# Eight experts written out, with all pass bounds read in the routing stage

## The chip, the core and the metric
The kernel runs on one core of one Trainium2 chip. Its five engines work side by side and meet only at semaphores: PE multiplies matrices (its weight loads, PEld, overlap the products), DVE and ACT do the elementwise work, POOL does part of it and issues the gathers and scatters, and SP issues most of the other DMAs. The metric is the device time of one execution, in microseconds (us), as the median of several runs.

## What is computed
The reference is a transformer layer on 2 x 2048 tokens of 256 channels. The first half is attention with 16 heads and relative positions, a residual and a layer norm. The second half, which the change touches, is a mixture of eight experts with two of them chosen for each token:

```python
probs = softmax(einsum('bsd,ed->bse', x, router_w))
token_probs, probs_idx = top_k(probs, 2)
# for each of the E = 8 experts, gates are the chosen probs, else 0
y = gelu(einsum('bsd,fd->bsf', x, wgw) + wgb, approximate=False)
h = y * (einsum('bsd,fd->bsf', x, w1w) + w1b)      # F = 1024
out = einsum('bsf,df->bsd', h, w2w) + w2b
acc = acc + out * g[..., None]
# then residual and layer norm
```

## The kernel before
The kernel has six stages, each a block of five instruction streams, one for each engine; a stage begins for all engines when all have ended the one before. They are projection, attention (by far the longest, to about 1904 us), norm, routing (`stage_route`, 1983 to 2102), experts (`stage_experts`, 2102 to 2754) and combine.

Routing computes for each token its two experts and, for each (token, expert) pair, a row (a slot) in a scratch tensor in which the rows of one expert lie together. POOL sends the tokens there with 64 indirect DMAs of 128 rows (L1207), and then waits until all have landed (`sent`). Meanwhile DVE writes the tile `bounds` (24 integers: for each expert the number of its first pass, of the end of its passes, and of the pass from which passes are short) and `starts` (the first row of each pass). ACT and DVE split expert 0's weights in f16 halves.

The expert stage works in passes. A long pass takes 256 rows of one expert (`BLK`), a short one 128. Within a pass there are eight steps `f`, of 128 of the 1024 hidden channels. PE computes gate and up products of a step (`gate_up`, L1326, 12 matmuls), ACT takes the gelu (L1379) with the bias of the step, DVE multiplies with the up half (L1453, tile `hid`), ACT and DVE split the result in two f16 halves (`hh`: L1384 the high one, L1458 the low one), and PE runs the down products two steps behind (`down_product`, L1338). At the end of a pass PE transposes the next rows (`turn_x`, L1315), ACT and DVE split them (`xh`: L1366, L1427), DVE adds the bias to the result (L1464) and SP stores it. PE's order is fixed: gate and up of steps 0, 1 and 2 (36 matmuls), then the down product of step 0, and so on. It therefore can't go beyond the 36 before DVE's first L1458.

How many passes an expert has is known only on the chip. The experts run in a loop over four pairs, written out twice in its body for the two weight buffers (`par`). At each expert every engine that works in passes reads the three bounds into registers (`value_load` in `span` and `blocks`, L1260 to L1268), and runs one loop over long passes and one over short ones. POOL has no passes. Once an expert begins, that is once the last down product of the expert before is done (`down`, L1405), it splits the next expert's weights: 24 casts (L1409) and 24 subtractions (L1414). For this it reads two bounds, ahead of its wait. ACT issues the loads of the weights two experts ahead (L1022, L1024). DVE copies the biases of the next expert into `bcur` (`load_biases`, L1431), since an address that depends on the loop's register serves the copy but no bias operand, and ACT waits for that copy (`biases`).

Of the kernel before, what the change touches and what calls it, by code (L numbers as in the profile page):

```python
# [33 lines left out]
P = 128  # L34
# [993 lines left out]
def stage_route(nc, d, g, w, x1, logits, gates, slots, bounds, starts):  # L1028
# [5 lines left out]
    with ExitStack() as ctx:  # L1034
# [38 lines left out]
        sent = sem("d_sent")  # L1073
        block = ctx.enter_context(nc.Block())

        @block.sync
        def _(sp):
            sp.dma_start(order[:, :, :].rearrange("p t e -> p (t e)"), d["c_order"]).then_inc(const_in, 16)
            sp.dma_start(before[:, :], d["c_before"]).then_inc(const_in, 16)
            sp.dma_start(count[:, :, :].rearrange("p t e -> p (t e)"), d["c_count"]).then_inc(const_in, 16)  # L1080

        @block.scalar
        def _(act):
# [8 lines left out]
            last.then_inc(w["high"], 1)  # L1092

        @block.tensor
        def _(pe):
            pe.wait_ge(hot, 1)
            rhs = both[:, :, :].rearrange("p t e -> p (t e)")
            nc.tensor.matmul(r_ps[:, 0, :], before[:, :], rhs, start=True, stop=True)
            nc.tensor.matmul(r_ps[:, 1, :], ones[:, :], rhs, start=True, stop=True).then_inc(counted, 1)

        @block.vector
        def _(dve):
# [80 lines left out]
            aside(V.tensor_copy(bounds[:, 2 * E:3 * E], whole[:, :]))  # L1183

# [26 lines left out]

def stage_experts(nc, d, g, w, bounds, starts):
# [4 lines left out]
    with ExitStack() as ctx:  # L1217
# [10 lines left out]
        bcur = sb("bcur", [P, 2, 2, FT], F32)  # L1228
# [25 lines left out]
        biases = sem("e_biases")  # L1254
# [5 lines left out]
        def span(eng, e):  # L1260
            lo = eng.value_load(bounds[0:1, bass.ds(e, 1)], min_val=0, max_val=NBLK - 2)
            hi = eng.value_load(bounds[0:1, bass.ds(e + E, 1)], min_val=2, max_val=NBLK)
            return lo, hi
# [11 lines left out]
        def _(sp):  # L1275
# [19 lines left out]
            sp.dma_start(b2[:, :, :].rearrange("p e n -> p (e n)"), d["b2"].to_broadcast([P, E * C])).then_inc(const_in, 16)  # L1295
            sp.wait_ge(x_turned, 1)
            load_x(BLK)
            with sp.Fori(0, E // 2) as pair:
                for par in range(2):
                    blocks(sp, pair * 2 + par, move)  # L1300
            _, total = span(sp, E - 1)
# [6 lines left out]
        def _(pe):  # L1308
# [35 lines left out]
            pe.wait_ge(const_in, 64)  # L1344
            turn_x(0)
            with pe.Fori(0, E // 2) as pair:
                for par in range(2):
                    pe.wait_ge(w_low, pair * 2 + (par + 1))
                    pe.sem_inc(passed, 1)

                    def multiply(blk, rows):
                        for f in range(FT):
                            gate_up(blk, f, par, rows)
                            if f >= 2:
                                down_product(blk, f - 2, par, rows)
                        turn_x(blk + 1)
                        down_product(blk, FT - 2, par, rows)
                        down_product(blk, FT - 1, par, rows)

                    blocks(pe, pair * 2 + par, multiply)  # L1360

        @block.scalar
        def _(act):
# [4 lines left out]
            def expert(e, par, load):  # L1368

                act.wait_ge(w_low, e + 1)  # L1370
                if load:
                    load_weights(act, d, w, e + 2, par)
# [15 lines left out]
                blocks(act, e, gate)  # L1388

            turned_high(0)  # L1390
            with act.Fori(0, E // 2 - 1) as pair:
                for par in range(2):
                    expert(pair * 2 + par, par, True)
            for par in range(2):
                expert(E - 2 + par, par, False)
# [4 lines left out]
        def _(pool):  # L1400
            def split_next(e, use, par):

                lo, _ = span(pool, e)
                pool.wait_ge(down, lo * FT + 8)
                pool.wait_ge(w_in[1 - par], use * 48)  # L1405
                pool.sem_inc(passed_w, 1)
                for n in range(3):
                    for at in PIECES:
                        last = nc.gpsimd.tensor_copy(wh[:, 1 - par, n, 0, at], raw[:, 1 - par, n, at])  # L1409
                last.then_inc(w_high, 1)  # L1410
                pool.wait_ge(w_high, e + 2)
                for n in range(3):
                    for at in PIECES:
                        last = nc.gpsimd.tensor_tensor(wh[:, 1 - par, n, 1, at], raw[:, 1 - par, n, at],  # L1414
                                                       wh[:, 1 - par, n, 0, at], ALU.subtract)
                last.then_inc(w_low, 1)

            with pool.Fori(0, E // 2 - 1) as pair:
                for par in range(2):
                    split_next(pair * 2 + par, pair + (1 + par), par)  # L1420
            split_next(E - 2, E // 2, 0)

        @block.vector
        def _(dve):
# [4 lines left out]
            def load_biases(e, par):  # L1429

# [200 lines left out]
```

## Time and profile before
| what | us |
|---|---|
| median of 3 runs | 2852.05 |
| lowest and highest run | 2848.91, 2854.41 |
| the profiled execution | 2851.87 |
| its span, first to last instruction | 2850.1 |
| PE busy (share of the span) | 2430.3 (85%) |
| DVE busy | 2023.0 (71%) |
| ACT busy | 1463.7 (51%) |
| POOL busy | 1001.3 (35%) |

The span is that of one execution, from the first to the last instruction; the 1.8 us around it belong to the time. Busy shares are means over stages with different limits. A row of the timeline gives start and duration of a run of equal instructions, and in brackets how long the engine was idle before it and what ended that; "issue" means that no other engine did. Reads into registers, branches and waits are no rows of their own: they lie in the "issue" time.

### The profile page before, as it was taken

What the parts mean: (1) busy time and instruction counts of PE and PEld (TensorE: products, weight loads), DVE (VectorE), ACT (ScalarE), POOL (GpSimd) and SP (SyncE); (2) the same over time, 40 slices, a digit from 0 to 9 for tenths busy, and PEclk for the clock granted to TensorE, in tenths of its full rate; (3) what the DMA queues carried; (4) which work ended last, traced back from release to release, by engine and by line L of the source; (5) the groups of instructions that cost most, each with busy time, mean ns of one, the idle gap of its engine ahead of it and who ended that gap; (6) DMA issues with size and microseconds to landing.
All of it is one profiled execution on the core that took longest, in us unless ns stands there. A gap on an engine that the chain in (4) does not pass through costs nothing. (4 is left out here: it accounts for less than half of the span.)

```text
span 2850.1 us, 59083 instructions
## 1 busy us (share of the span) xinstructions
PE 2430.3 (85%) x18056; PEld 1262.1 (44%) x18057; DVE 2023.0 (71%) x4426; ACT 1463.7 (51%) x1957; POOL 1001.3 (35%) x1280
## 2 busy tenths in 40 slices
PE   5839999999999999999999999977038999999950
PEld 2403433433433433334333333336027777877740
DVE  4549998998998998998998999815324444444446
ACT  3403666666766666666666666652014444433320
POOL 6613432423423424324233233241662421233026
PEclk9857999999999999999999999988569999999985
DMA  8996011111111111111111010012332221120024
GB/s 221 230 154 229 21 42 36 29 34 36 34 35 29 35 34 29 35 38 36 27 38 37 24 38 22 1 37 87 111 120 71 79 71 58 50 72 28 31 61 141
DMA packets 167814, 180.64 MB, mean 63 GB/s; under 512 B 26392, under 2 KB 150296, under 8 KB 167448
## 3 DMA queue, kind: packets, MB, share of 16 engines
q1 hardware_dynamic: 140360, 116.04, 16.2%
q10 hardware_dynamic: 16896, 29.63, 3.5%
q0 software_dynamic: 10320, 31.99, 3.2%
q8 instruction: 126, 2.06, 0.3%
q14 instruction: 112, 0.92, 0.1%
HBM read 115.32 MB, written 61.87 MB: 62 GB/s over the span
## 5 line engine op out<-in xcount | busy, mean ns | idle before, releaser
L765 DVE TENSOR_REDUCE part<-mx_ps 128x1 f32<-128x512 f32 (+1 forms) x2048 | 1240.9, 651 | 132.5 <-PE mx_ps L538 105.6
L709 ACT ACTIVATE prob<-sc_ps 128x1024 f32<-128x1024 f32 x1024 | 992.4, 1021 | 465.8 <-PE sc_ps L563 275.9
L538 PE MATMUL mx_ps<-kmax,qop 96*128 96x512 f16 (+3 forms) x2400 | 712.0, 350 | 51.3 <-DMA qop<-scratch_qs 46.8
L575 PE MATMUL acc<-prob,vals 128*32 128x512 f32 x4096 | 547.0, 606 | 5.9 <-POOL prob L835 5.9
L538 PEld LDWEIGHTS mx_ps<-kmax,qop 96*128 96x128 f16 x2400 | 210.4, 98 | 594.4 <-DVE part L765 330.5
L807 POOL TENSOR_SCALAR_AFFINE_SELECT prob<-prob 128x256 f32<-128x256 f32 x256 | 103.8, 406 | 1010.2 <-ACT prob L709 1010.2
L1326 PE MATMUL gu<-xh,half 128*128 128x256 f16 (+1 forms) x3744 | 408.4, 264 | 23.0 <-issue 19.2
L1326 PEld LDWEIGHTS gu<-xh,half 128*128 128x128 f16 x3744 | 333.7, 99 | 69.5 <-issue 30.3
L563 PE MATMUL sc_ps<-qop,kexp 97*128 97x512 f16 (+3 forms) x1280 | 360.4, 347 | 3.9 <-ACT joint L709 0.8
L1453 DVE SCALAR_TENSOR_TENSOR hid<-gu,bcur,act_out 128x256 f32<-128x256 f32 (+1 forms) x312 | 140.3, 450 | 312.4 <-ACT act_out L1379 311.2
L560 PE MATMUL sc_ps<-qop,kexp 97*128 97x512 f16 (+3 forms) x1152 | 328.3, 348 | 3.4 <-ACT prob L709 2.9
L1379 ACT ACTIVATE act_out<-gu,bcur 128x256 f32<-128x256 f32 (+1 forms) x312 | 139.2, 446 | 356.9 <-PE gu L1326 355.8
L769 DVE CUSTOM_DVE_ANT_0 masked<-mx_ps,mask 128x384 f32<-128x384 f32 x512 | 281.5, 550 | 22.8 <-PE mx_ps L543 22.7
L1338 PE MATMUL ye_ps<-half,hh 128*128 128x256 f16 x1632 | 226.2, 273 | 28.1 <-DVE hh L1458 27.2
L709 ACT ACTIVATE joint<-sc_ps 128x1024 f32<-128x1024 f32 x128 | 124.6, 1021 | 165.0 <-PE sc_ps L568 164.1
L835 POOL TENSOR_TENSOR prob<-prob,joint 128x256 f32<-128x256 f32 x256 | 185.2, 724 | 21.3
L1338 PEld LDWEIGHTS ye_ps<-half,hh 128*128 128x128 f16 x1632 | 147.7, 98 | 71.4 <-DVE hh L1458 32.5
L1409 POOL CAST half<-raw 128x256 f16<-128x256 f32 x168 | 58.2, 400 | 340.4 <-PE ye_ps L1338 331.1
L543 PE MATMUL mx_ps<-kmax,qop 96*128 96x128 f16 x1536 | 175.3, 224 | 2.0
L543 PEld LDWEIGHTS mx_ps<-kmax,qop 96*128 96x128 f16 x1536 | 112.5, 99 | 139.9 <-DVE part L765 117.2
L807 POOL TENSOR_SCALAR_AFFINE_SELECT joint<-joint 128x1024 f32<-128x1024 f32 x128 | 137.3, 1094 | 68.1 <-ACT joint L709 67.6
L575 PEld LDWEIGHTS acc<-prob,vals 128*32 128x32 f32 x4096 | 80.8, 108 | 155.2 <-issue 137.5
(151 smaller groups left out, 2022.5 us busy)
## 6 DMA issues: line engine op xcount, KB each, us to landing
qop<-scratch_qs SPq DMA_DIRECT2D x480, 64.0 KB, 2.3
raw<-in_w ACTq DMA_DIRECT2D x16, 1024.0 KB, 10.0
scratch_xs<-zero POOLq DMA_DIRECT2D x23, 512.0 KB, 13.1
xin<-scratch_xs SPq DMA_DIRECT2D x41, 256.0 KB, 2.7
scratch_qs<-stg SPq DMA_DIRECT2D x16, 512.0 KB, 6.4
scratch_vs<-vst SPq DMA_DIRECT2D x32, 256.0 KB, 7.0
raw<-in_wg ACTq DMA_DIRECT2D x8, 1024.0 KB, 5.3
scratch_ys<-yout SPq DMA_DIRECT2D x29, 256.0 KB, 2.1
```

Source lines behind the costliest of these rows:

```text
L538: last = nc.tensor.matmul(bank[:, col:col + width], q(cls), kmax[0:NSPLIT, h, run[0] * P:run[0] * P + width], start=True, stop=True, skip_ ...
L543: last = nc.tensor.matmul(bank[:, n * P:(n + 1) * P], q(cls), kmax[0:NSPLIT, h, T * P:(T + 1) * P], start=(n == 0), stop=(n == 2), skip_gr ...
L560: last = nc.tensor.matmul(out[:, 0:split], k(t), q(HIGH, 0, split), start=True, stop=True, skip_group_check=True)
L563: last = nc.tensor.matmul(out[:, split:CH], k(t), q(LOW, split, CH), start=True, stop=True, skip_group_check=True)
L575: last = nc.tensor.matmul(acc[32 * h:32 * h + 32, :], vals[:, key_block(c, step), h, :], prob[:, (2 * step + h // 2) % NP, h % 2, :], star ...
L709: nc.scalar.activation(into, sc_ps[:, pair, :, :], ACT.Exp, scale=SCALE).then_inc(exped, 1)
L765: nc.vector.reduce_max(into, mx_ps[:, pos % NM, 0:width], AX).then_inc(slot_free, 1)
L769: nc.vector.tensor_tensor_reduce(out=masked[:, :], in0=mx_ps[:, pos % NM, 0:3 * P], in1=mask[:, :], scale=1.0, scalar=2 * NEG, op0=ALU.add ...
L807: return nc.gpsimd.affine_select(out=tile, in_=tile, pattern=blocks + [[-sign, P]], compare_op=op, fill=0.0, base=0, channel_multiplier=sign)
L835: nc.gpsimd.tensor_tensor(into, into, high[:, pair, :, cols], ALU.add).then_inc(joined, 1)
L1326: last = nc.tensor.matmul(gu[:, f % 4, n, 0:rows], wh[:, par, n, wp, at:at + P], xh[:, xp, ct, 0:rows], start=(ct == 0 and k == 0), stop=( ...
L1338: last = nc.tensor.matmul(y_ps[:, i, :], hh[:, f, hp, i * P:(i + 1) * P], wh[:, par, 2, wp, f * C:(f + 1) * C], start=(f == 0 and i == 0 a ...
```

## The change
The loop over pairs goes; a Python loop writes the eight experts out one behind the other, each with its loops over long and short passes. All engines, POOL too, read 16 bounds (the ends and the middles; an expert's first pass is the end of the one before) once, in the routing stage, and keep them in registers (`load_bounds`). For this DVE waits for its last cast into `bounds` and raises `bounded`. Biases are taken from `ball` with fixed addresses, so `bcur`, `load_biases` and the semaphore `biases` go. The sequence of compute instructions within a pass stays.

```diff
+def load_bounds(eng, bounds):
+
+    his = [eng.value_load(bounds[0:1, E + e:E + e + 1], min_val=2, max_val=NBLK) for e in range(E)]
+    mids = [eng.value_load(bounds[0:1, 2 * E + e:2 * E + e + 1], min_val=1, max_val=NBLK - 1) for e in range(E)]
+    return [0] + his[:-1], mids, his
...
         @block.sync
...
+            sp.wait_ge(bounded, 1)
+            limits["SP"] = load_bounds(sp, bounds)
...
             last.then_inc(w["high"], 1)
+            act.wait_ge(bounded, 1)
+            limits["ACT"] = load_bounds(act, bounds)
...
             nc.tensor.matmul(r_ps[:, 1, :], ones[:, :], rhs, start=True, stop=True).then_inc(counted, 1)
+            pe.wait_ge(bounded, 1)
+            limits["PE"] = load_bounds(pe, bounds)
...
             aside(V.tensor_copy(bounds[:, 2 * E:3 * E], whole[:, :]))
+            dve.wait_ge(own, links[0])
+            dve.sem_inc(bounded, 1)
...
             last.then_inc(w["low"], 1)
+            limits["DVE"] = load_bounds(dve, bounds)
...
                     pool.indirect_dma_start(out=g["xs"], out_offset=bass.IndirectOffsetOnAxis(ap=slots[:, k, t:t + 1], axis=0),
                                             in_=x1[:, t, :], in_offset=None).then_inc(sent, 16)
+            pool.wait_ge(bounded, 1)
+            limits["POOL"] = load_bounds(pool, bounds)
             pool.wait_ge(sent, 16 * 2 * NT)
...
-        def blocks(eng, e, body):
-
-            lo, hi = span(eng, e)
-            mid = eng.value_load(bounds[0:1, bass.ds(e + 2 * E, 1)], min_val=1, max_val=NBLK - 1)
+        def blocks(eng, limits, e, body):
+
+            lo, mid, hi = (at[e] for at in limits)
             with eng.Fori(lo, mid) as blk:
                 body(blk, BLK)
             with eng.Fori(mid, hi) as blk:
...
-            with pe.Fori(0, E // 2) as pair:
-                for par in range(2):
-                    pe.wait_ge(w_low, pair * 2 + (par + 1))
-                    pe.sem_inc(passed, 1)
...
+            for e in range(E):
+                pe.wait_ge(w_low, e + 1)
+                pe.sem_inc(passed, 1)
...
-                act.wait_ge(biases, e + 1)
...
-                                                 bias=bcur[:, par, 0, f:f + 1]).then_inc(gated, 1)
+                                                 bias=ball[:, 0, e, f:f + 1]).then_inc(gated, 1)
...
+            for e in range(E - 1):
+                nxt = 1 - e % 2
+                pool.wait_ge(down, limits[0][e] * FT + 8)
+                pool.wait_ge(w_in[nxt], ((e + 1) // 2 + 1) * 48)
...
-            load_biases(0, 0)
+            limits = limits_of["DVE"]
             turned_low(0)
-            with dve.Fori(0, E // 2) as pair:
-                for par in range(2):
-                    e = pair * 2 + par
-                    dve.wait_ge(biases, e + 1)
-                    dve.sem_inc(passed, 1)
-                    load_biases((e + 1) % E, 1 - par)
```

On PE, at the change from expert 0 to expert 1, this stood in a row before (`ye_ps` is the down product, `gu` gate and up; "ISA" is a register or semaphore instruction):

```order
L1271 REGISTER_ALU
L1271 COMPARE_AND_BRANCH
L1348 REGISTER_ALU
L1261 ISA [waits w_low]
L1261 TENSOR_LOAD bounds
L1261 ISA x2
L1262 ISA
L1262 TENSOR_LOAD bounds
L1262 ISA x2
L1268 ISA
L1268 TENSOR_LOAD bounds
L1268 ISA x2
```

and at the same place this stands now:

```order
L1349 MATMUL ye_ps<-half,hh 128x256 x2
L1282 REGISTER_ALU
L1282 COMPARE_AND_BRANCH
L1280 UNCONDITIONAL_BRANCH [waits w_low]
L1280 ISA
L1332 ISA [waits e_x_low]
L1337 MATMUL gu<-xh,half 128x256 [waits e_hidden]
```

The three loads of `bounds` are gone from between the last down product and the next gate-and-up product, on PE as on ACT, DVE and SP.

On POOL, from the last sends of the routing stage into the expert stage, this stood before:

```order
L1207 DMA scratch_xs<-x,slots 11776x256 x31
L1034 UNCONDITIONAL_BRANCH [waits d_sent]
L1399 UNCONDITIONAL_BRANCH [waits barrier_Pool_Activation_PE_DVE_SP_gather]
L1418 UNCONDITIONAL_BRANCH
L1418 ISA
L1261 TENSOR_LOAD bounds
L1261 ISA x2
L1262 ISA
L1262 TENSOR_LOAD bounds
L1262 ISA x2
```

and now, with the middle of the sixteen loads left out:

```order
L1224 DMA scratch_xs<-x,slots 11776x256 x31
L1030 TENSOR_LOAD bounds [waits d_bounded]
L1030 ISA x2
...
L1031 TENSOR_LOAD bounds
L1031 ISA x2
L1041 UNCONDITIONAL_BRANCH [waits d_sent]
L1408 UNCONDITIONAL_BRANCH [waits barrier_Pool_Activation_PE_DVE_SP_gather]
L1418 CAST half<-raw 128x256 [waits e_down,w_in1]
```

The loads moved from behind the stage's end to ahead of the wait for the sent rows, and are sixteen in place of two for each expert.

## Rows read from the trace of the kernel before
**Rows 1.** Stretches: length, busy us and count of each engine, clock, DMA share, GB/s.
```profile
2102.00:2754.00 652.00, 590.34 (x5536) 499.85 (x5536) 305.44 (x712) 262.54 (x674) 173.59 (x336) 0.97 0.18 61
```
**Rows 2.** Groups by form, PE, 2109 to 2752: busy, mean ns, idle before and releasers.
```profile
L1326 PE MATMUL gu<-xh,half 128*128 128x256 f16 x2784 | 344.9, 279 | 22.1 <-issue 19.2 <-DVE xh L1427 2.9
L1338 PE MATMUL ye_ps<-half,hh 128*128 128x256 f16 x1632 | 226.2, 273 | 28.1 <-DVE hh L1458 27.2
```
**Rows 3.** Timeline (start, us, instruction, idle before), PE, expert 0 to 1.
```profile
2187.38 0.97 PE L1338 MATMUL ye_ps<-half,hh 128*128 128x256 f16 x6 [0.28 <-DVE hh L1458]
2190.95 4.10 PE L1326 MATMUL gu<-xh,half 128*128 128x256 f16 x36 [2.59 <-issue]
2197.34 0.82 PE L1338 MATMUL ye_ps<-half,hh 128*128 128x256 f16 x6 [2.29 <-DVE hh L1458]
```
**Rows 4.** Timeline, PE, expert 1 to 2, 3 to 4 and 6 to 7.
```profile
2258.00 5.47 PE L1326 MATMUL gu<-xh,half 128*128 128x256 f16 x36 [2.98 <-issue]
...
2415.29 0.97 PE L1338 MATMUL ye_ps<-half,hh 128*128 128x256 f16 x6 [0.28 <-DVE hh L1458]
2419.22 6.75 PE L1326 MATMUL gu<-xh,half 128*128 128x256 f16 x36 [2.96 <-issue]
2426.01 0.83 PE L1338 MATMUL ye_ps<-half,hh 128*128 128x256 f16 x6
...
2667.32 0.97 PE L1338 MATMUL ye_ps<-half,hh 128*128 128x256 f16 x6 [0.28 <-DVE hh L1458]
2670.84 5.56 PE L1326 MATMUL gu<-xh,half 128*128 128x256 f16 x36 [2.55 <-issue]
2676.59 0.83 PE L1338 MATMUL ye_ps<-half,hh 128*128 128x256 f16 x6 [0.18 <-DVE hh L1458]
```
**Rows 5.** Timeline, POOL, the casts at expert 0 to 1 and 1 to 2.
```profile
2188.62 8.31 POOL L1409 CAST half<-raw 128x256 f16<-128x256 f32 x24 [59.65 <-PE ye_ps L1338]
...
2255.28 8.31 POOL L1409 CAST half<-raw 128x256 f16<-128x256 f32 x24 [41.77 <-PE ye_ps L1338]
```
**Rows 6.** Timeline, DVE, expert 0 to 1, 1 to 2 and 3 to 4.
```profile
2192.97 0.48 DVE L1453 SCALAR_TENSOR_TENSOR hid<-gu,bcur,act_out 128x256 f32<-128x256 f32 x1 [3.59 <-ACT act_out L1379]
...
2194.68 2.52 DVE L1458 TENSOR_TENSOR hh<-hid,hh 128x256 f16<-128x256 f32 x1
...
2263.11 0.76 DVE L1458 TENSOR_TENSOR hh<-hid,hh 128x256 f16<-128x256 f32 x1
...
2425.47 0.41 DVE L1458 TENSOR_TENSOR hh<-hid,hh 128x256 f16<-128x256 f32 x1
```
**Rows 7.** Timeline, PE, between two short passes of expert 0.
```profile
2178.11 2.18 PE L1326 MATMUL gu<-xh,half 128*128 128x128 f16 x36 [0.46 <-DVE xh L1427]
```
**Rows 8.** Stretches of one us at expert 1 to 2; the clock is third from the end.
```profile
2256.00:2257.00 1.00, 0.00 (x0) 0.00 (x0) 0.24 (x1) 0.00 (x0) 1.00 (x5) 1.00 0.29 83
...
2258.00:2259.00 1.00, 1.00 (x5) 0.72 (x6) 0.00 (x0) 0.84 (x1) 1.00 (x4) 0.50 1.02 401
```
**Rows 9.** Timeline of POOL, DVE and ACT at the start of the expert stage.
```profile
2104.48 8.32 POOL L1409 CAST half<-raw 128x256 f16<-128x256 f32 x24 [9.37 <-issue]
...
2109.47 3.35 DVE L1431 COPY bcur<-ball 128x16 f32<-128x16 f32 x1 [87.77 <-DMA b<-in_b]
2112.74 0.68 DVE L1427 TENSOR_TENSOR xh<-xe_ps,xh 128x512 f16<-128x512 f32 x1
...
2110.65 0.60 ACT L1366 ACTIVATE xh<-xe_ps 128x512 f16<-128x512 f32 x1 [110.30 <-PE xe_ps L1315]
```
**Rows 10.** POOL's last send, its landing; combine's chain (POOLq, its queue) and last gather.
```profile
2094.14 0.97 POOL L1207 DMA_INDIRECT scratch_xs<-x,slots  x1 [0.30 <-issue]
...
DMA to landing us min/median/max: 2.4/2.4/4.3
...
2821.20 1.23 POOLq L1473
...
2835.48 0.94 POOL L1499 DMA_INDIRECT yb<-scratch_ys,slots  x1 [0.30 <-issue]
```

More of the change, by code:

```diff
@@ L1295, in _ @@
             sp.dma_start(b2[:, :, :].rearrange("p e n -> p (e n)"), d["b2"].to_broadcast([P, E * C])).then_inc(const_in, 16)
+            limits = limits_of["SP"]
             sp.wait_ge(x_turned, 1)
             load_x(BLK)
[L1298 to L1301 removed]
+            for e in range(E):
+                blocks(sp, limits, e, move)
+            total = limits[2][E - 1]
             sp.wait_ge(y_out, total * 16 + 16)
@@ L1386, in gate @@
                     turned_high(blk + 1)
-                blocks(act, e, gate)
+                blocks(act, limits, e, gate)
+            act.wait_ge(const_in, 64)
+            limits = limits_of["ACT"]
             turned_high(0)
[L1391 to L1395, printed above, removed]
+            for e in range(E):
+                expert(e, limits)
             for par in range(2):
@@ L1400, in _ @@
         def _(pool):
[L1401 to L1405, printed above, removed]
+            limits = limits_of["POOL"]
+            for e in range(E - 1):
+                nxt = 1 - e % 2
+                pool.wait_ge(down, limits[0][e] * FT + 8)
+                pool.wait_ge(w_in[nxt], ((e + 1) // 2 + 1) * 48)
                 pool.sem_inc(passed_w, 1)
@@ L1413, in split_next @@
                     for at in PIECES:
-                        last = nc.gpsimd.tensor_tensor(wh[:, 1 - par, n, 1, at], raw[:, 1 - par, n, at],
-                                                       wh[:, 1 - par, n, 0, at], ALU.subtract)
+                        last = nc.gpsimd.tensor_tensor(wh[:, nxt, n, 1, at], raw[:, nxt, n, at], wh[:, nxt, n, 0, at],
+                                                       ALU.subtract)
                 last.then_inc(w_low, 1)
[L1418 to L1421, printed above, removed]
         @block.vector
@@ new lines, in _, with multiply @@
+            for e in range(E):
+                dve.sem_inc(passed, 1)
+                def multiply(blk, rows):
+                    for f in range(FT + 1):
+                        if f < FT:
+                            dve.wait_ge(gated, blk * FT + f + 1)
+                            nc.vector.scalar_tensor_tensor(
+                                out=hid[:, f % 4, 0:rows], in0=gu[:, f % 4, 1, 0:rows], scalar=ball[:, 1, e, f:f + 1],
+                                in1=act_out[:, f % 4, 0:rows], op0=ALU.add, op1=ALU.mult).then_inc(hidden, 1)
+                        if f >= 1:
+                            dve.wait_ge(h_high, blk * FT + (f - 1) + 1)
+                            nc.vector.tensor_tensor(hh[:, f - 1, 1, 0:rows], hid[:, (f - 1) % 4, 0:rows],
+                                                    hh[:, f - 1, 0, 0:rows], ALU.subtract).then_inc(h_low, 1)
+                    turned_low(blk + 1)
+                    dve.wait_ge(down, blk * FT + FT + 8)
+                    dve.wait_ge(y_out, blk * 16 + 16)
+                    some = slice(0, rows // P)
+                    nc.vector.tensor_tensor(yout[:, some, :], y_ps[:, some, :],
+                                            b2[:, e:e + 1, :].to_broadcast([P, rows // P, C]), ALU.add
+                                            ).then_inc(y_ready, 1)
+                blocks(dve, limits, e, multiply)
@@ L1586, in build @@
             }
-            stage_route(nc, d, g, w, x1, logits, gates, slots, bounds, starts)
-            stage_experts(nc, d, g, w, bounds, starts)
+            limits = {}
+            stage_route(nc, d, g, w, x1, logits, gates, slots, bounds, starts, limits)
+            stage_experts(nc, d, g, w, bounds, starts, limits)
         stage_combine(nc, d, g, x1, gates, slots, out)
```

62 lines of the change are left out of this document (18 added, 44 removed).

## The prediction, made before the run
> **What bounds the kernel now.** I read the stretches by stage first. The change touches the routing stage, which ends before 2102, and the expert stage, 2102 to 2754; there PE is busy 590 of 652 us and the granted clock is 0.97 on the mean, where full is 1.00 and the lower level 0.50 [rows 1]. So the expert stage is PE's, and what can be won is PE's idle time there. The view of groups by line puts 22.1 us of it in front of the gate-and-up products (L1326), and 19.2 of those are marked "issue": PE waited for no other engine [rows 2]. The timeline shows that these are seven waits, one at each change of expert, 2.55 to 2.98 us each [rows 3, 4]. That is where PE reads its three pass bounds (`span` and `blocks`, L1260 to L1268). Taken alone, this says that some 19 us are to be had.
>
> The timeline of the other engines says something else. At the change from expert 0 to 1 PE ends its last down product at 2188.35 (2187.38 + 0.97) and can begin the next expert's first down product at 2197.34, 8.99 us later; but what ends that wait is not PE's own issue, it is DVE's `hh` (L1458), 2.29 us of it [rows 3]. That L1458 took 2.52 us, where one without trouble takes 0.41 [rows 6]. It started while POOL was casting the next expert's weights (24 casts in a row, 8.31 us, from 2188.62 to 2196.93 [rows 5]) and ended at 2197.20, just after them. At the next change it started at 2263.11 and ended 0.28 us after the casts did (2255.28 + 8.31 = 2263.59 [rows 5, 6]). L1453 beside it, with one operand from PSUM, took its usual 0.48 during the casts [rows 6]. So an L1458 that comes while the casts run ends only when they do. The Trainium skill says what would make the two collide (GPSIMD Engine Reference, Key points): POOL shares its SBUF interfaces with VectorE, in contention with instructions that have two SBUF inputs, as L1458 has; by that rule an earlier L1458 is held as well, and the rows above are of that kind. Five of the six changes with casts behind them read alike, the first of them shown: first down product 8.93 to 8.99 us after the last one. Two changes differ. At 3 to 4 PE ran slow and came 9.75 us after (2416.26 to 2426.01); at 6 to 7 there is no weight left to cast, and it is 8.30 us (2668.29 to 2676.59) [rows 4].
>
> **The change part by part.** *Reads at a change of expert.* Before, each engine reads three bounds there; the change takes them out. Without them PE starts as between two short passes of one expert: 0.46 us after its last down product, when DVE's `xh` is there [rows 7]. But the casts start 0.27 us after that same product, as now (2188.62 against 2188.35), so they end 8.58 after it and `hh` lets PE go at about 8.99. For five changes that is their time now: gain 0. At 3 to 4 it is 9.75 to 8.99, gain 0.8. At 6 to 7 nothing holds L1458: 0.46 + 4.10 (36 products at full clock [rows 3]) + 0.18 for `hh` [rows 4] = 4.74 in place of 8.30, gain 3.6.
>
> *What PE then waits for, and the clock.* PE's wait does not vanish at the six, it moves: 36 products are done at 0.46 + 4.10 = 4.56, and PE idles until 8.99, 4.4 us in one piece, where it had 2.6 to 3.0 in front of them and up to 2.3 behind. The granted clock fell to 0.50 around six of the seven gaps; at 1 to 2 it was still 1.00 between 2256 and 2257, in the gap, and 0.50 when the products ran [rows 8]. So the slow stretch lay on the 36 products: 5.47, 5.77, 6.75, 5.67, 5.77 and 5.56 us at the six in place of 4.10, mean 5.83 (first, longest and last shown) [rows 3, 4]. At four of those six it cost nothing, since the casts outlasted it. After the change the long idle stands behind the 36, and the slow stretch falls on the down product and what follows, where PE sets the pace alone. Its price by these rows is 5.83 - 4.10 = 1.7 us each, from 1.4 to 2.65. Six of them: 10.4 us lost, between 8.2 and 15.9. No row shows PE after an idle of 4.4 us in this place, so the other end is 0, if the clock is not lost; I take the 1.7, since shorter gaps lost it six times in seven.
>
> *Start of the stage.* `load_biases` goes. DVE's first copy of biases started at 2109.47 and was held until 2112.82, by the casts that ran to 2112.80, so the rest of `xh` (L1427), for which PE waits, began at 2112.74, though ACT's half was there at 2111.25 [rows 9]. Without the copy L1427 starts at 2111.25: 1.5 us gained, and at worst 0, if PE is then at the lower clock for that much longer. ACT has its three reads less here, so it is no later than now with its first gelu.
>
> *Sixteen reads on each engine in the routing stage.* PE, ACT, SP and DVE do them while POOL sends rows, until 2095.11 (2094.14 + 0.97 [rows 10]); at at most 0.99 us a read (2.98 for three) that is 16 us within more than 70 us of idling: no cost. DVE's added wait for its own last cast of bounds stands behind the slots that POOL waits for, so no send is later. POOL reads after its 64 sends, and behind its reads stand the wait for the rows' landing and the stage's end, for which everyone waits. Its reads are not in the trace as rows; PE's bound them: (2.55 - 0.46)/3 = 0.70 to 2.98/3 = 0.99 us, 16 of them 11.2 to 15.9 us. What covers them: in the last stage, with the same kind of instruction, POOL's queue was at its last line at 2821.20 while the last gather began only at 2835.48, so the queue runs 14.3 us ahead of the work [rows 10]. Then the reads start at 2094.14 - 14.3 = 2079.9 and end by 2091.0 to 2095.7; the last send lands at 2096.5 (2.4 us after its start [rows 10]). Cost 0. The Trainium skill has a floor of about 600 ns for a register load (DMA: Bandwidth & Descriptors, Latency and other measured facts), an estimate of 9.6 us for the sixteen, and the sum would be the same.
>
> *The rest.* ACT's table load in every long pass of experts 2 and 4, and DVE's bias copies, go from engines that are not the bound between changes (`issue` and `hh` are all that PE's groups name [rows 2]): 0. SP has two reads less at the end of the stage, behind which it waits for the last rows to land anyway: 0.
>
> **Sum.** The profiled execution took 2851.87 us, its span 2850.1, the median of three is 2852.05, so the profile stands for it. Gains 0.8 + 3.6 + 1.5 = 5.8 (unrounded); loss 10.4; net +4.6: **2856.6 us** against the median, slightly slower. Own range of this case: losses 8.2 to 15.9, start gain 0 to 1.5, so +2.4 to +11.6: 2854.4 to 2863.6.
>
> **Rivals.** (A) *The clock holds, or its loss is hidden.* For: at 0 to 1 two idles, 2.59 and 2.29, passed at full clock [rows 3]. Against: the six others lost it. Then only the 5.8 stands: 2846.2. (B) *L1458 gets through the casts when it comes early.* Then every first down product comes at 4.74: the seven distances add to 62.9 us now, 33.2 then, so 29.7 + 1.5 less: 2821, or 2835 if only half. Against: every L1458 and the first bias copy, held 3.35 us [rows 9], waited for the end of the casts; the copy came when 40% of them were still to do. (C) *Slower: POOL's reads are not covered.* If the queue reaches them only when the last send is done, at 2095.11, they end at 2106.3 to 2111.0, 9.8 to 14.5 behind the landing at 2096.5, and all of it is on the path: 2866 to 2871. It decides from where the queue's lead drops under the reads' 11 us, less the landing's 2.4. Against: rows 10. The Trainium skill's queue depth for GpSimd is 8 (TensorE: Matmul & The Clock Gate, first table): eight sends at 1.27 would be 10.2 us of lead, reads over at 2095.1 to 2099.8 and 0 to 3.3 us exposed; the trace's 14.3 is more than that. (D) *The written-out code is fetched late.* Each expert's code is now entered once. Before, the first entry into the second body (0 to 1) cost 2.59 against 2.55 at the last [rows 3, 4], so a first entry shows no price; one of up to 2.6 would be under the casts at six changes and add 2.6 at the last, inside the range.
>
> **How the numbers follow.** Chances: forecast 0.74 (with D), A 0.12, B 0.06, C 0.08. The range of 8 in 10 takes the forecast's own and A: 2845.5 to 2864. What a measurement can tell from no change is 0.2%, 5.7 us: under 2846.3 faster, over 2857.8 slower. The forecast's range lies across the upper bound, somewhat more of it below: 0.41 same, 0.33 slower. A is half and half faster and same; B faster; C slower. Faster 0.12, same 0.47, slower 0.41.
>
> **What would show it.** In the new profile: PE's "issue" wait before the gate-and-up products falls from 19.2 us to under 4; the wait for DVE's `hh` grows from 27.2 us [rows 2] to near 50; L1458 shows durations over 4 us, six of them, ending with the casts; the first down product comes 8.9 to 9.0 us after the last one at six changes and 4.7 at the last; the granted clock is 0.50 after those, not before; and from the last send's end to ACT's first `xh` it is still 15.5 us (2095.11 to 2110.65), and 1.5 less than now from there to L1427. I am wrong if the 15.5 is 25 (C), if the six come earlier than 8.9 (B), or if the clock stays at 1.00 (A).

## The result and the profile after

| | before | after |
|---|---|---|
| median, us | 2851.36 | 2821.34 |
| lowest and highest of 4 runs | 2848.91, 2854.41 | 2819.49, 2824.35 |
| profiled execution, its span | 2851.87, 2850.1 | 2824.35, 2822.4 |
| ratio, 95% interval | | 0.9901, 0.9885 to 0.9916 |

The change makes the kernel 1.0% faster, 30 us. The forecast was 2856.6; the time is that of rival (B), 2821. The profiled executions of the two kernels differ by 27.7 us of span, and that is what is taken apart here.

Groups by form of PE in the expert stage after (columns as in [rows 2], to which they answer), then the whole stage as a stretch (as [rows 1]):

```profile
L1337 PE MATMUL gu<-xh,half 128*128 128x256 f16 x2784 | 334.0, 273 | 4.9 <-DVE xh L1431 4.9
L1349 PE MATMUL ye_ps<-half,hh 128*128 128x256 f16 x1632 | 226.1, 273 | 27.5 <-DVE hh L1453 26.6
```
```profile
2102.00:2734.00 632.00, 578.55 (x5536) 495.06 (x5536) 300.76 (x703) 255.29 (x668) 181.62 (x341) 0.98 0.19 64
```

The 19.2 us of "issue" are gone, as forecast. But the wait for `hh`, which was to grow from 27.2 to near 50, is 26.6, and the gate-and-up products themselves take 334.0 in place of 344.9: 10.9 us of slow clock won where I forecast 10.4 lost. The timeline of PE at the change from expert 0 to 1, and at the last one (answers to [rows 3, 4]):

```profile
2188.14 0.97 PE L1349 MATMUL ye_ps<-half,hh 128*128 128x256 f16 x6 [0.28 <-DVE hh L1453]
2189.57 4.10 PE L1337 MATMUL gu<-xh,half 128*128 128x256 f16 x36 [0.46 <-DVE xh L1431]
2193.90 0.83 PE L1349 MATMUL ye_ps<-half,hh 128*128 128x256 f16 x6 [0.23 <-DVE hh L1453]
...
2643.84 0.97 PE L1349 MATMUL ye_ps<-half,hh 128*128 128x256 f16 x6 [0.28 <-DVE hh L1453]
2645.26 4.10 PE L1337 MATMUL gu<-xh,half 128*128 128x256 f16 x36 [0.46 <-DVE xh L1431]
2649.55 0.82 PE L1349 MATMUL ye_ps<-half,hh 128*128 128x256 f16 x6 [0.18 <-DVE hh L1453]
```

The first down product comes 4.79 us after the last one (2189.11 to 2193.90), at all six changes with casts behind them, and 4.74 at the last, as forecast for the last alone. Each of the seven has its 36 products in 4.10 us. Why it needs no 8.99 stands in the rows of POOL and DVE at the same change (to [rows 5, 6]):

```profile
2189.31 8.93 POOL L1418 CAST half<-raw 128x256 f16<-128x256 f32 x24 [58.96 <-PE ye_ps L1349]
```
```profile
2193.31 0.46 DVE L1453 TENSOR_TENSOR hh<-hid,hh 128x256 f16<-128x256 f32 x1
...
2194.62 0.41 DVE L1453 TENSOR_TENSOR hh<-hid,hh 128x256 f16<-128x256 f32 x1
...
2196.99 0.65 DVE L1453 TENSOR_TENSOR hh<-hid,hh 128x256 f16<-128x256 f32 x1
```

DVE's low half of `hh` (L1458 before, L1453 now) came 4.00 us into the casts and took 0.46 us; two more came and went before the casts ended. Now it is POOL that gives way: three casts grew from 0.40 to about 0.6 us, and the 24 take 8.93 in place of 8.31.

The seven distances add to 33.5 us in place of 62.9: 29.4 won. The start of the stage gives the rest (to [rows 9, 10]; POOL, ACT, DVE):

```profile
2097.31 0.97 POOL L1224 DMA_INDIRECT scratch_xs<-x,slots  x1 [0.30 <-issue]
2105.88 8.32 POOL L1418 CAST half<-raw 128x256 f16<-128x256 f32 x24 [7.59 <-DVEq L1435]
...
2113.38 0.60 ACT L1377 ACTIVATE xh<-xe_ps 128x512 f16<-128x512 f32 x1 [110.01 <-PE xe_ps L1326]
...
2114.09 0.69 DVE L1431 TENSOR_TENSOR xh<-xe_ps,xh 128x512 f16<-128x512 f32 x1 [89.22 <-ACT xh L1377]
```

From the last send's end (2098.28) to ACT's first `xh` it is 15.1 us, before 15.5; DVE's half starts 0.71 after ACT's, before 2.09. That is 1.8 us won. The sends as a whole lie 3.1 to 3.2 us later in this execution, behind stages that the change leaves alone. 29.4 + 1.8 - 3.2 = 28.0; the spans differ by 27.7.

### The profile page after: what moved, and what is told of

It is laid out like the page before. It is cut to its first block and busy times, and to the rows that moved or that the text cites. A ratio compares the mean times of both kernels' runs of the same rounds, so it can differ in the third digit from the quotient of the medians.

```text
span 2822.4 us, 58720 instructions
## 1 busy us (share of the span) xinstructions
PE 2414.0 (86%) x18056; PEld 1255.5 (44%) x18056; DVE 2018.8 (72%) x4416; ACT 1454.8 (52%) x1949; POOL 1004.2 (36%) x1279
## 5 line engine op out<-in xcount | busy, mean ns | idle before, releaser
L1337 PE MATMUL gu<-xh,half 128*128 128x256 f16 (+1 forms) x3744 | 397.4, 259 | 5.8 <-DVE xh L1431 5.8
L1448 DVE SCALAR_TENSOR_TENSOR hid<-gu,ball,act_out 128x256 f32<-128x256 f32 (+1 forms) x312 | 140.4, 450 | 290.8 <-ACT act_out L1389 289.6
L1389 ACT ACTIVATE act_out<-gu,ball 128x256 f32<-128x256 f32 (+1 forms) x312 | 139.5, 447 | 345.7 <-PE gu L1337 344.7
L1349 PE MATMUL ye_ps<-half,hh 128*128 128x256 f16 x1632 | 226.1, 273 | 27.5 <-DVE hh L1453 26.6
L825 POOL TENSOR_TENSOR joint<-joint 128x1024 f32<-128x1024 f32 x64 | 149.5, 2356 | 0.0
```

The lines of the kernel that those rows point to most:

```text
L1337: last = nc.tensor.matmul(gu[:, f % 4, n, 0:rows], wh[:, par, n, wp, at:at + P], xh[:, xp, ct, 0:rows], start=(ct == 0 and k == 0), stop=( ...
L1349: last = nc.tensor.matmul(y_ps[:, i, :], hh[:, f, hp, i * P:(i + 1) * P], wh[:, par, 2, wp, f * C:(f + 1) * C], start=(f == 0 and i == 0 a ...
```

## The experiments

The open question: why was the low half of `hh` held to the end of the casts before, and let in after? Nearly all kernels below are the changed kernel with one more edit. Where a ratio stands there were more runs of both. The kernel before took 2858.8, 2841.7, 2856.3, 2852.9 and 2859.3 us beside the five groups, so a single time compares only within its group. "Arrival" is the start of the first low half of `hh` less the start of the casts. It is called held if it lasts to about the end of the casts, and let in if it lasts under 1 us and ends ahead of them. Lines left out of an edit are marked by three dots.

### First group (before: 2858.82): reads, copies or addresses

**e1_reads_all**
```diff
+        READ_AT_CHANGE = ("sync", "tensor", "scalar", "vector", )
...
             lo, mid, hi = (at[e] for at in limits)
+            if eng in [getattr(nc, n) for n in READ_AT_CHANGE]:
+                lo = eng.value_load(bounds[0:1, e:e + 1], min_val=0, max_val=NBLK - 2)
+                hi = eng.value_load(bounds[0:1, E + e:E + e + 1], min_val=2, max_val=NBLK)
+                mid = eng.value_load(bounds[0:1, 2 * E + e:2 * E + e + 1], min_val=1, max_val=NBLK - 1)
```


> The changed kernel with three reads of bounds put back at each change of expert, on PE, ACT, DVE and SP (POOL keeps its registers; no bias copies). It asks why DVE's low half of hh (L1453 after, L1458 before) was held to the end of POOL's casts before and not after. Theory PLACE (what counts is how late into the 24 casts it comes: 4.0 us after, 6.1 to 8.0 before): reads delay PE by 2.6 us or more, so it is held again, durations over 2 us, first down product 8.9 to 9.0 us after the last one at the changes with casts, time about 2848. Theory READS (DVE's own reads among the casts set the port against it): the same here. Theory COPY (the bias copy among the casts) and theory ADDRESS (the tiles behind bcur lie 128 bytes lower per partition now): it gets through in about 0.5 us, first down product at about 2.6 + 4.1 + 0.2 = 6.9 to 7.3, time 2836 to 2840.

**e2_reads_pe**: the same with `READ_AT_CHANGE = ("tensor", )`, so that PE alone reads.

> As e1_reads_all, but only PE reads at a change; DVE, ACT and SP don't. PLACE: held as in before, first down product at 8.9 to 9.0. READS, COPY and ADDRESS: not held, first down product at 6.9 to 7.3, time 2836 to 2840. If e1 is held and e2 is not, READS stands and PLACE falls.

**e3_copies** (the tile `bcur`, the semaphore `biases`, ACT's wait for it and the bias operands are as in the kernel before, too)
```diff
...
+            load_biases(0, 0)
             turned_low(0)
             for e in range(E):
+                dve.wait_ge(biases, e + 1)
                 dve.sem_inc(passed, 1)
+                load_biases((e + 1) % E, (e + 1) % 2)
```


> The changed kernel with the bias copies and their tile bcur put back (written out, fixed addresses), no reads at a change. COPY: the copy among the casts leaves POOL with the port, so the low half of hh is held, duration about 4.3 us, first down product at 8.9 to 9.0, and the first copy at the stage's start is held until the casts end, 1.4 us lost there. PLACE and READS: first down product at 4.8 as in after, time within 3 us of 2821. ADDRESS: held too.

**e4_tile**
```diff
         ball = sb("ball", [P, 2, E, FT], F32)
+        bcur = sb("bcur", [P, 2, 2, FT], F32)
```


> The changed kernel with the tile bcur allocated and never used, so that all tiles behind it have their addresses of before. ADDRESS: the low half of hh is held to the end of the casts, first down product at 8.9 to 9.0, as in before. PLACE, READS, COPY: as after, 4.8, time within 3 us of 2821.

Measured: 2857.15, 2856.37, 2832.54 and 2832.75 us. With reads, on all engines or on PE alone, the arrivals are 5.67 to 7.48, all twelve are held, and nearly the whole gain is gone. Without, all twelve arrive at 4.00 and are let in. The arrival in e3 and e4 is the changed kernel's, so the copies and the addresses do nothing to it. DVE's own reads add nothing to PE's (e1 against e2). What is left is that PE's reads make `hh` late. (That a bias operand cannot take its address from a register, the reason given for the copies, is shown by no run.) PE, POOL and DVE of e2 at expert 0 to 1:

```profile
2193.42 0.97 PE L1355 MATMUL ye_ps<-half,hh 128*128 128x256 f16 x6 [0.28 <-DVE hh L1459]
2196.55 4.10 PE L1343 MATMUL gu<-xh,half 128*128 128x256 f16 x36 [2.16 <-issue]
2203.31 0.83 PE L1355 MATMUL ye_ps<-half,hh 128*128 128x256 f16 x6 [2.66 <-DVE hh L1459]
```
```profile
2194.59 8.32 POOL L1424 CAST half<-raw 128x256 f16<-128x256 f32 x24 [58.94 <-PE ye_ps L1355]
```
```profile
2200.28 2.89 DVE L1459 TENSOR_TENSOR hh<-hid,hh 128x256 f16<-128x256 f32 x1
```

### Second group (before: 2841.72): where is the step, and is it POOL's queue

**f1_scan** (`idle_ps` is an unused bank; i1, i2, g1 to g3, h3 and h4 use the same with other counts)
```diff
                 pe.sem_inc(passed, 1)
+                for k in range((0, 7, 9, 11, 13, 16, 18, 0)[e]):
+                    nc.tensor.matmul(idle_ps[:, 0, :], wh[:, e % 2, 0, 0, 0:P], wh[:, e % 2, 0, 0, 0:BLK],
+                                     start=True, stop=True, skip_group_check=True)
```


> The first four runs left PLACE standing: the first low half of hh (L1453) was let in at 4.0 us after the casts' start in all 12 changes of the runs without reads on PE, and held in all 12 with them, where it came at 5.67 or later. Here PE multiplies into an unused bank 7, 9, 11, 13, 16 and 18 times at the six changes in turn, so that L1453 comes some 0.3, 0.5, 0.75, 0.95, 1.3 and 1.5 us later, at 4.3 to 5.5. Theory QUEUE (once POOL's sequencer has handed over the last cast, near 4.4 us by the queue's lead of some 12 instructions, POOL keeps the port to the end): the first one or two are let in, from about 4.5 on they are held. Theory LATE (anything short of 5.0 to 5.6 passes, by the bias copy held at 4.99 in before): four pass, two are held. Theory PHASE (it depends on where within a cast it comes): no threshold, held and let in mixed.

2842.62 us. Arrivals 4.13 and 4.35 are let in; 4.60, 4.79, 5.12 and 5.33 are held, as QUEUE had said and LATE had not. The second and third change:

```profile
2248.12 8.93 POOL L1422 CAST half<-raw 128x256 f16<-128x256 f32 x24 [37.90 <-PE ye_ps L1350]
...
2322.11 8.32 POOL L1422 CAST half<-raw 128x256 f16<-128x256 f32 x24 [48.59 <-PE ye_ps L1350]
```
```profile
2252.47 0.46 DVE L1457 TENSOR_TENSOR hh<-hid,hh 128x256 f16<-128x256 f32 x1
...
2326.71 3.99 DVE L1457 TENSOR_TENSOR hh<-hid,hh 128x256 f16<-128x256 f32 x1
```

A quarter of a microsecond later on the way in costs 3.5 us of waiting. No row that my prediction shows had an arrival on the near side of this step: 6.07 and later for L1458, 4.99 for the held bias copy. PHASE falls: 4.35, let in, and the 6.07 that was held in the kernel before both came 0.22 us after the start of the running cast (a cast starts every 0.34 us).

**f2_piece512** (**f3_reads_piece128** is e2 with this edit, and 128 in both places)
```diff
...
+                CAST_PIECES = [slice(k, k + 512) for k in range(0, CT * F, 512)]
                 for n in range(3):
-                    for at in PIECES:
+                    for at in CAST_PIECES:
```
**f4_reads_shallow** (e2, with each of the 24 casts raising `stepped`)
```diff
...
+                    if k >= 2:
+                        pool.wait_ge(stepped, e * 24 + k - 1)
+                    last = nc.gpsimd.tensor_copy(wh[:, nxt, n, 0, at], raw[:, nxt, n, at])
+                    last.then_inc(stepped, 1)
...
```


> The changed kernel with the casts in 12 pieces of 512 in place of 24 of 256; L1453 comes 4.0 us into them as before. QUEUE: twelve are handed over at once, so L1453 is held to the end of the casts at six changes, first down product at 8.5 to 9.0 us after the last one, time some 20 to 28 us over that of e4_tile (2832.8 on this chip). LATE (a time into the chain): let in, 4.8, time as e4_tile.

> e2_reads_pe (PE reads three bounds at a change; L1453 came at 5.67 to 7.48 and was held) with the casts in 48 pieces of 128. QUEUE: the last is handed over only at about 36/48 of the chain, 6 us or later, so the arrivals at 5.7 (changes 0, 2 and 4) are let in, first down product near 6.9, the later ones held or let in by a hair. LATE: all held, duration to the end of the casts, as in e2.

> e2_reads_pe again, 24 casts, but POOL waits before each cast for the one two back, so its sequencer never is more than one cast ahead. QUEUE: L1453 is let in at all six changes although it comes at 5.7 or later, first down product at 6.9 to 7.3 (slower only where the clock was lost), time 10 us under e2 (2856.4) less what the waits add to the casts. LATE: held as in e2.

2827.90, 2840.04 and 2844.12 us. f2: let in at all six (0.79 us each, as it waits for a longer cast to end). f3: let in at all six, at 5.68 to 7.31. f4: held at all six, though each cast waited for the one two back. QUEUE falls with f2 and f4, LATE with f3: the same 5.7 us are held among casts of 256 and let in among casts of 128. POOL and DVE of f3 at the third change:

```profile
2330.57 12.32 POOL L1425 CAST half<-raw 128x128 f16<-128x128 f32 x48 [46.65 <-PE ye_ps L1355]
```
```profile
2336.25 0.42 DVE L1460 TENSOR_TENSOR hh<-hid,hh 128x256 f16<-128x256 f32 x1
```

### Third group (before: 2856.30): size, count, place; and the price of POOL's reads

g1_scan512 and g2_scan128 are f1 with other counts and f2's casts, of 512 and of 128; g3_layouts gives each change its own list of casts.

> So far: with 24 casts of 256 the first L1453 is let in up to 4.35 us after their start and held from 4.60 on, whatever the queue (a cast that waits for the one two back changed nothing, so QUEUE fell); with 12 casts of 512 (6.7 us) it was let in at 4.0, with 48 of 128 (11.5 us) up to 7.3. Here 12 casts of 512 with the arrival moved by products into an unused bank to some 4.35, 4.6, 5.0, 5.4, 5.8 and 6.1 us. Theory SHARE (a fixed share of the chain, about 0.54 and over 0.63, has no single value; but if there is one for each chain it shows here as one step): let in first, held from one arrival on. Theory SIZE (only chains of 256 hold): let in at all six.

> 48 casts of 128 (11.5 us), the arrival moved to some 7.5, 8.0, 8.6, 9.3, 10.0 and 10.8 us. If a count of casts that are left decides (11 of 24 were left at the step found), the step lies at 37 of 48 casts, 8.8 us: three let in, three held. If SIZE: all let in. If a share of 0.54 to 0.63: all held, against what f3 showed at 7.3.

> One arrival, 5.1 us, at all six changes, and another cut of the same casts at each: (1) one of 512, then 22 of 256; (2) 22 of 256, then one of 512; (3) 12 of 256, then 24 of 128; (4) 12 of 256, then 6 of 512; (5) 6 of 512, then 12 of 256; (6) 24 of 256, which must be held. Theory END (held once some 11 casts or fewer are left): let in at (3) alone. Theory START (held once 13 casts are done): let in at (5) alone, where only 11 are done at 5.1. Theory SIZE (the cast that runs when it comes must not be a 256): let in at (3) and (4).

| | cut of the casts | arrival, us | |
|---|---|---|---|
| g1 | 12 of 512 | 4.36, 4.57, 5.00, 5.44, 5.77 | let in |
| g1 | 12 of 512 | 6.10 (0.94 long, past the casts' end) | to the end |
| g2 | 48 of 128 | 7.52, 7.95, 8.64, 9.27, 10.03, 10.79 | let in |
| g3 | 1 of 512, 22 of 256 | 5.12 | held |
| g3 | 22 of 256, 1 of 512 | 5.11 | held |
| g3 | 12 of 256, 24 of 128 | 5.12 | 1.57 us, then let in |
| g3 | 12 of 256, 6 of 512 | 4.82 | let in |
| g3 | 6 of 512, 12 of 256 | 5.12 | let in |
| g3 | 24 of 256 | 5.11 | held |

2831.60, 2861.94 and 2850.72 us. END falls, as (4) and (5) of g3 were let in, and with it a fixed share of the chain: 5.77 of 6.8 us passed in g1, where 4.60 of 8.3 did not in f1. SIZE fails at the last line but one, where the running cast was a 256.

**g4_pool_reads3**
```diff
-            limits["POOL"] = load_bounds(pool, bounds)
+            for again in range(3):
+                limits["POOL"] = load_bounds(pool, bounds)
```


> The changed kernel with POOL's sixteen reads in the routing stage made three times, 48 of them. It prices a term that I set to 0 because POOL's queue runs ahead of the sends by 14.3 us. By that cover, and 0.70 to 0.99 us a read, 48 reads take 33.6 to 47.5 us and stick out by 17 to 31 us, from the last send's end to ACT's first xh 32 to 46 us in place of 15.1. If more than that covers them the time stays within 5 us of after; if nothing covered the sixteen, each added sixteen costs its full 11 to 16 us (22 to 32 in all) and so did the first.

2841.44 us. POOL and ACT from the last send on:

```profile
2101.49 0.97 POOL L1224 DMA_INDIRECT scratch_xs<-x,slots  x1 [0.30 <-issue]
2122.09 8.32 POOL L1419 CAST half<-raw 128x256 f16<-128x256 f32 x24 [19.63 <-DVEq L1436]
...
2130.18 0.60 ACT L1378 ACTIVATE xh<-xe_ps 128x512 f16<-128x512 f32 x1 [122.57 <-PE xe_ps L1327]
```

From the last send's end to ACT's `xh` it is 27.7 us, 12.6 more than with sixteen; I had expected 17 to 31 more. So reads there do come onto the path once there are enough of them, while the sixteen, at 15.1 us against 15.5 without them, are covered. Rival (C) had a real mechanism and the wrong threshold.

### Fourth group (before: 2852.92): a cheaper edit, and counts and sizes again

h1_before512 is f2's edit in the kernel before, h2_after512 is f2 again, h3_counts and h4_sizes are as g3 with other lists.

> The kernel before, its 24 casts of 256 made 12 of 512 (6.7 us in place of 8.3), nothing else. If the casts alone were what cost the 30 us, this would bring most of it: L1458 is let in and nothing waits for their end. By PE's own reads and its clock (2.6 to 3.0 us of reads, 36 products in 4.1 at one change and 5.5 to 6.8 at the others) L1458 comes at 6.1 to 8.0 us into the casts, so only 0.3 to 1.9 us are to be had at a change, about 3 us in all: ratio 0.998 to 1.000.

2849.45 us, ratio 0.9986 (0.9971 to 1.0001), as expected: longer pieces alone are not the gain, as `hh` is late there by PE's reads and its slow clock (arrivals 6.02 to 8.58). The first bias copy at the start of the stage, at 5.03 us, was let in (0.64 us) among these casts of 512; at 4.99 among casts of 256 it had been held for 3.35.

> The changed kernel with 12 casts of 512, as f2_piece512, timed. In the profile the first down product came 0.3 us later at six changes than with 256 (the first L1453 waits 0.3 us for a longer cast to end), and the casts end 1.8 us sooner, for which nobody waits. Expected: 2 us over the changed kernel, ratio to before 0.990 to 0.992. Under 0.989 it would beat the changed kernel, and the casts' end mattered after all.

2826.53 us, ratio 0.9912 (0.9896 to 0.9929), as expected. So casts of 512 add nothing to the change: it does not beat the changed kernel's 0.9901, with which its interval overlaps.

> What decides between let in and held. SIZE in part stood (512 and 128 let in at all arrivals, 256 held from the 14th cast on), END fell. Theory START: in a chain, a cast of 256 gives way only if fewer than 13 casts stand before it. Cuts and place of the arrival: (1) 6 of 512, then 256, arriving in the 15th cast, 6.3 us; (2) 8 of 128, then 256, arriving at 4.0 in the 15th; (3) 16 of 128, then 256, arriving at 4.3 in the 18th; (4) 2 of 512, then 256, at 4.6 in the 13th; (5) 4 of 512, then 256, at 5.1 in the 13th; (6) 4 of 512, then 256, at 5.6 in the 14th. START: held at 1, 2, 3, 6, let in at 4 and 5. A time from the start (4.35 to 4.60 us): let in at 2 and 3, held at 1, 4, 5, 6.

> Cuts of 192, 224, 240, 288, 320 and 384 at the six changes in turn, the arrival at 5.6 us (the last two 6.4), past the 13th cast except for 384. If 256 is special (its length against some cycle), all are let in. If it is a band of lengths, the neighbours 240 and 288 are held too.

2848.40 and 2852.45 us. h3: held at all six, against START and against a time: at (4) and (5) only 12 casts stood before it, and at (2) it came at 4.00 and was held for 5.17. DVE at (2), where the casts ran from 2248.93 to 2257.83:

```profile
2252.93 5.17 DVE L1473 TENSOR_TENSOR hh<-hid,hh 128x256 f16<-128x256 f32 x1
```

h4: cuts of 192, 240, 288, 320 and 384 are held (3.80, 3.28, 2.90, 1.81, 1.37 us), so 256 is not special; with 224 the first took 0.69 and the next, at 6.86, was held for 2.59. I have no rule that tells for an arbitrary cut of the casts whether the first comer is let in. What stands: it was let in at every arrival among casts of 128 alone and of 512 alone, but for two that came in the last two casts of 512 (6.10 in g1, 6.48 in h1); among 24 of 256 up to 4.35 us and never from 4.60 on; in mixed cuts mostly not.

### Fifth group (before: 2859.30): does the first let in the rest, and the world of the forecast

**i1_probe** (PE has 16 products into the unused bank at each of the six changes)
```diff
                 dve.sem_inc(passed, 1)
+                for k in range((0, 0, 1, 2, 3, 4, 0, 0)[e]):
+                    dve.value_load(bounds[0:1, e:e + 1], min_val=0, max_val=NBLK)
+                if 1 <= e <= 5:
+                    dve.wait_ge(w_low, e + 1)
+                    nc.vector.tensor_tensor(probed[:, :], b2[:, 0, :], wh[:, e % 2, 0, 0, 0:C], ALU.subtract)
```


> In the changed kernel the L1453 that come at 5.3 and 7.7 us are let in, though a first one at those times is held: it looks as if the first to be let in opens the casts for the later ones. Here L1453 comes at 5.1 us (16 products into an unused bank) at all six changes, where it is held, and DVE does one subtraction like it, into a tile that nobody reads, ahead of it: at about 0.6, 1.3, 2.0, 2.7 and 3.4 us into the casts at the first five changes, none at the sixth. Theory OPENS: wherever the added subtraction is let in and lengthens a cast, L1453 is let in too, first down product near 5.9; held at the sixth. Theory EACH (every arrival stands for itself): the added one is let in, L1453 is held at all six, about 3.3 us.

2844.78 us. OPENS holds in six cases of six, and EACH falls. The added subtraction lengthened one cast (the 3rd, 4th, 6th, 8th or 10th) to 0.59 us at each of the five changes, and there L1453 (L1463 here) at 5.1 us took 0.56 or 0.57 and the first down product came 6.0 us after the last; at the sixth, without it, L1453 was held for 3.47. At all six it came in the 15th cast, so it is not that fewer casts stood before it. DVE at the first and at the sixth:

```profile
2198.37 0.64 DVE L1452 TENSOR_TENSOR probed<-b,half 128x256 f16<-128x256 f32 x1
...
2203.11 0.56 DVE L1463 TENSOR_TENSOR hh<-hid,hh 128x256 f16<-128x256 f32 x1
...
2585.54 3.47 DVE L1463 TENSOR_TENSOR hh<-hid,hh 128x256 f16<-128x256 f32 x1
```

A bias copy that comes early does not do this: it got in at 0.4 to 0.9 us, in the kernel before and in e3, but lengthened no cast. This one, in the kernel before, is followed by the L1458 of [rows 6] that was held for 2.52:

```profile
2189.16 0.22 DVE L1431 COPY bcur<-ball 128x16 f32 x1
```

**i2_all_held**: f1 with 13 products at all six changes.

> The changed kernel with 13 products into an unused bank at each of the six changes (1.4 us, of which 0.5 was idle), so that the first L1453 comes at 4.8 us into the casts and is held at all six. This is the world that my prediction assumed: no reads at a change, L1453 held to the end of the casts, first down product 8.99 us after the last, PE idle 3.8 us in one piece behind the 36 products. My sum gave +4.6 us against before (own range +2.4 to +11.6), ratio 1.0016 (1.0008 to 1.0041). By f1_scan, where four of six were held and the clock was at 0.50 for 3 to 5 us after each, a held change costs 7.3 us over one let in (4.1 late, 3.2 by the clock): six of them 44 us over the changed kernel, ratio 1.004 to 1.007.

2863.78 us, ratio 1.0016 (1.0006 to 1.0025). All six were held for 3.8 us, first down product 8.92 us after the last. Here is the forecast's world, and the time lies inside my own range for it; the 1.004 to 1.007 that I expected from f1 was too much. That it is 1.0016, my sum's own figure, is in part luck: its interval runs from 1.7 to 7.1 us where the sum has 4.6, and of the clock's 10.4 us in it 7.9 were found. PE at expert 0 to 1 and 1 to 2, and one us of the latter (clock third from the end, as [rows 8]):

```profile
2202.70 0.83 PE L1350 MATMUL ye_ps<-half,hh 128*128 128x256 f16 x6 [3.57 <-DVE hh L1457]
2203.36 1.47 PE L1338 MATMUL gu<-xh,half 128*128 128x256 f16 x12
2204.67 0.82 PE L1350 MATMUL ye_ps<-half,hh 128*128 128x256 f16 x6
...
2269.30 1.46 PE L1350 MATMUL ye_ps<-half,hh 128*128 128x256 f16 x6 [3.57 <-DVE hh L1457]
2270.55 2.54 PE L1338 MATMUL gu<-xh,half 128*128 128x256 f16 x12
2272.93 0.82 PE L1350 MATMUL ye_ps<-half,hh 128*128 128x256 f16 x6
```
```profile
2270.00:2271.00 1.00, 1.00 (x7) 0.69 (x6) 0.00 (x0) 0.00 (x0) 1.00 (x2) 0.50 0.40 126
```

The same 18 products took 1.97 us at the first change and 3.63 at the second, at 0.50 clock: 1.66 lost. At the next four 1.35 to 1.67 were lost, 7.9 in all.

## Why the prediction was wrong, by its steps

1. *"So an L1458 that comes while the casts run ends only when they do."* **This step failed.** The runs put in its place: among 24 casts of 256 it was let in where it came at 4.00 to 4.35 us, was held from 4.60 on, and the one that is let in opens them for the rest. So the term for five changes, gain 0, was wrong, and so was the 0.8 at 3 to 4. Without the reads it comes at 4.00, which is 4.20 behind the last product, where PE's 36 products are done at 0.46 + 4.10 = 4.56. I had the 4.56 and did not ask which row had tested an L1458 that comes by then. The five L1458 that were held had come at 6 us or later (the sixth, at 3 to 4, only after the casts), and late because of the very reads that the change removes and, in four of the five, the slow clock behind them. Some 25 of the 29.4 us won at the changes come from here: 20.9 at the five that I put at gain 0, and 5.0 in place of 0.8 at 3 to 4. The other terms held: 3.6 at the last, no "issue" left.
2. *What PE then waits for, and the clock: 10.4 us lost.* It hung on step 1 and fell with it: PE's waits at a change are 0.46 and 0.23 us, and the 10.9 us of slow products are recovered. For its own case it was of the right kind and a little large: i2 lost the clock at five changes of six, 7.9 us, where I had six, 10.4 us, and at least 8.2.
3. *Start of the stage: 1.5 gained.* Held: 1.4 between ACT's and DVE's `xh`, and 0.4 ahead of them.
4. *Sixteen reads in the routing stage: 0.* Held: the time from the last send to ACT's `xh` did not grow. Thirty-two more on POOL cost 12.6 us and not 17 or more, so a read is cheaper, or better covered, than I had it. If the cover is the 14.3 us of the queue and the 2.4 of the landing, as I took it, a read takes (12.6 + 14.3 + 2.4) / 48 = 0.61 us, an estimate, where I had 0.70 to 0.99. Rival (C) is out.
5. *Bias copies, table loads, SP: 0.* Held for the copies (e3 against e4, 2832.54 and 2832.75) and not tried alone for the others.
6. Rival (A), the clock holds, came true only as a part of (B). Rival (B) had the right arithmetic: 29.7 + 1.5 against 29.4 + 1.8; that its 2821 fits to the microsecond is luck, as the sends alone lie 3 us later in the profiled execution. I gave it 0.06 because the held bias copy came "when 40% of them were still to do"; the step lies where 45 to 48% of them are. The other bias copy, at 0.54 us, was let in, and I did not weigh it. Rival (D), code fetched late, shows no price on PE: every expert's code is entered once now, and PE's wait at each change is the 0.46 us of [rows 7].

The Trainium skill (SBUF — State Buffer, SBUF: two separate sides) says that of a VectorE instruction with two SBUF inputs and a GpSimd instruction that reads SBUF, whichever starts first gets the shared ports for the whole instruction and the other blocks. The trace agrees where it is let in: with casts of 512 the first one took 0.79 us, for the running cast alone, and the next cast gave way and grew from 0.61 to 0.80. It disagrees where it is held: 3.99 us in f1 is some eleven casts of 0.34, not one.

## What to carry to other kernels

A wait that is always seen at one length may be one only because the thing that you are about to remove makes its waiter late; ask at what time the waiter will come then, and whether any row shows one that came at that time. Where DVE has instructions with two SBUF inputs beside a long run of POOL's, try to bring the first of them early into the run, if need be an idle one of 0.6 us: among 24 casts of 256 it cost POOL 0.2 us and let the later ones in. With another cut this must be measured again: among casts of 224 the first was let in and the second held. And removing register reads at a loop's turn was worth more here than their own time: 30 us against 19.2, through the port and the clock.

## What the runs showed of the hardware

- DVE's two-input subtraction was held by back-to-back casts of POOL for up to 5.3 us (in h3, some 14 casts), or let in after one. For 24 casts of 256 the step lies between 4.35 and 4.60 us; the queue's depth, the tiles' addresses, the place within a cast, a count and a share of the casts were tried or read and do not explain it. Its cause stays open.
- Once one was let in and lengthened a cast, every later one among the same casts of 256 got in too, in 31 changes of 31.
- After 3.57 us of idling PE kept full clock at one change and ran at 0.50 for some 3 us at the next, on the same instructions.
